# Graph network, two layers on one core: a new order of DVE's and ACT's steps in the stage between the layers

## The chip, the core and the metric

The kernel runs on one core of a Trainium2 chip. The metric is the device time of one execution in microseconds. A core has a matrix engine (PE), a vector engine (DVE), a scalar engine (ACT), a general engine that here only issues indirect DMAs (POOL) and a sequencer that issues the plain DMAs (SP). Each runs its own list of instructions in order; they wait for each other by semaphores that count upwards.

## The reference, cut to what matters

A graph of 12500 nodes with 160 features each (64 scalars, 32 vectors of three) and 212500 edges goes through two message-passing layers with a residual each:

```
h = relu(layernorm(x));  x = x + layer0(h, edge data, src, dst)   # messages summed at dst
h = relu(layernorm(x));  x = x + layer1(h, edge data, src, dst)   # messages summed at src
```

A layer makes weights for each edge with a small network from the edge's features (layer 1: `relu(edge_feature @ W_fc1) @ W_fc2`), gathers the features of the edge's other node, multiplies them with the weights and the edge's direction, and sums the messages at the node. Layer 0 divides the sums by the number of edges and applies linear maps, among them the gate `alpha * conv`.

## The kernel before, in words

The edges are sorted by their node, so that the sums become matrix products with one-hot matrices. Five stages follow each other: sorting the edges for layer 0, layer 0's messages, a stage between the layers (`middle`), layer 1's messages, and the final sums. Layer 1 needs the edges sorted by the other node, with their weights; of the 208 chunks of 1024 edges that this takes, 156 are done beside layer 0's messages and the last 52 in `middle`. The change touches `middle` alone.

`middle` does two jobs, interleaved in 104 steps. In each step it takes one **block** of 128 nodes (98 in all) and half a **chunk** of edges. Each engine has its own function `step_`, which lists its share of the step; `turns` writes out steps 0 to 7 and 96 to 103 and runs the others in a loop of four steps. `behind(n, f)` calls `f` for the block that came n steps before. `chunk(step, it, s, odd)` gives a chunk in the even steps (odd = 0) or in the odd ones, so a chunk takes a pair of steps.

A block's way: SP loads its sums of layer 0. PE turns them (`trans`), ACT moves the result (`move`, L1166), PE multiplies by the output weights (`product`, L1125) into the single bank `res`. DVE's `add_conv` (L1279 to L1291) scales this by the edge count and adds it to the node's features: L1279, L1281 and L1283 prepare the factor, L1286 is the first to read `res` and waits for PE's `mm_ready`, L1291 signals `x_done`, for which PE's next `product` waits. DVE's `node_stats` (L1303 to L1310) takes mean and variance. ACT takes the root (`root`, L1203), DVE its inverse (`inverse_root`, L1317). PE turns the node's features (`node_turn`), ACT moves them (`node_move`), PE multiplies them (`node_product`, L1142 and L1143), ACT scales them out (`finish`, L1219), SP stores them.

A chunk's way: a rank for each edge says where its row goes. DVE makes the one-hots of the edges' bins (`bin_hot`: L312, and the counts, L323), PE adds up the counts of all partitions (`counts`, L393, followed in the same function by the next chunk's hidden layer, L1076), DVE multiplies and sums (L332, L342, L351). PE makes the weights of the edges in two halves (`weights`, L465), ACT evicts them (`evict`, L1172), the second half in the odd step behind `place` (L1195). DVE adds the edge's direction, key and index (L1265 to L1271, which signals `copied`). POOL then waits for `copied`, for the evictions and for `place`, and issues eight scatter sends of 128 rows each (L1065). Every second chunk DVE also compares the edges within a partition, for two chunks at once (L359 to L381).

PE's order in a step is `trans`, `counts` (even steps), `product` of the block before, `weights`, `node_turn`, `node_product`. DVE's chunk work is all in its function `prepare`; before the change the one-hots of chunk c + 1 are made at the end of its even part:

```
rank_add(dve, r, c, s // 2, c - 1 if known >= 2 else None)
bin_hot(nc, dve, r, g, c + 1, 1 - h, c if known >= 1 else None)
```

Of the kernel before, what the change touches and what calls it, by code (L numbers as in the profile page):

```python
# [301 lines left out]
def bin_hot(nc, dve, r, g, c, s, free):  # L302

    bin_one_hot(dve, r, g, c, s, free)
    bin_count(nc, dve, r, c, s, free)


def bin_one_hot(dve, r, g, c, s, free):

    if free is not None:  # L310
        dve.wait_ge(r.prod_ready, free)
    dve.tensor_tensor(r.hot[s][:, :, :], wide(g.iota_bin[:, :], CHUNK_TILES, NBIN),  # L312
                      tall(r.hi[:, bass.ds((c + r.c0) * CHUNK_TILES, CHUNK_TILES)], CHUNK_TILES, NBIN),
                      ALU.is_equal).then_inc(r.hot_made, 1)
# [621 lines left out]
def middle(nc, t, g):  # L936
# [5 lines left out]
    def behind(lag, fn):  # L942
        def run_(step, it, s):
            if step is not None and not 0 <= step - lag < NBLK:
                return
            q = s - lag
            fn(None if step is None else step - lag, it + q // DEEP, q % DEEP)
        return run_
# [7 lines left out]
    with ExitStack() as ctx:  # L956
# [34 lines left out]
        r = rank_buffers(L1, sb, sem, g, g.ps[0], g.hi1, place, 2, NCHUNK0)  # L991
# [163 lines left out]
        @block.scalar  # L1155
        def _(act):
            def hidden_act(c, h):
                act.wait_ge(hid_ready, c + 1)
                act.activation(hT[h][:, :], hid[:, :], ACT.Relu).then_inc(hT_ready, 1)

            def move(step, it, s):
                b = it * DEEP + s
                act.wait_ge(t_ready, b + 1)
                if step is None or step >= 2:
                    act.wait_ge(mm_ready, b - 1)
                act.activation(aggT[s % 2][:, :, :], agg_bank.rearrange("p (k c) -> p k c", c=P), ACT.Copy  # L1166
                               ).then_inc(aT_ready, 1)

            def evict(c, h, odd):
                for i in PAIRS[2 * odd:2 * odd + 2]:  # L1170
                    act.wait_ge(w_ready, c * 4 + 2 * odd + 2)
                    act.activation(later[h][:, 2 * i:2 * i + 2, 0:L1.wnum].bitcast(F32),  # L1172
                                   w_bank[i][:, 0:2 * L1.wnum].rearrange("p (k c) -> p k c", k=2), ACT.Copy
                                   ).then_inc(evicted, 1)

            def prepare(step, it, s):
                w = chunk(step, it, s, 0)
                if w is not None:
                    c, h, n, known = w
                    act.wait_ge(norm, c * 2 + 2)  # L1180
                    if known >= 1:
                        act.wait_ge(inverse, c)
                    act.activation(dist[1][:, :], dist[0][:, :], ACT.Sqrt).then_inc(dist_ready, 1)
                    if known >= 1:
                        act.wait_ge(w_ready, c * 4)
                    if step is None or step < MID_STEPS - 2:
                        hidden_act(c + 1, 1 - h)
                    if known >= 2:
                        act.wait_ge(sent[h], CHUNK_TILES * 16 * n)
                    evict(c, h, 0)  # L1190
                w = chunk(step, it, s, 1)
                if w is not None:
                    c, h, n, known = w
                    act.wait_ge(r.ranked, c * 2 + 2)
                    act.activation(place[h][:, :], r.rank_f[h][:, :], ACT.Copy).then_inc(r.place_here, 1)  # L1195
                    evict(c, h, 1)

            def root(step, it, s):
                b = it * DEEP + s
                act.wait_ge(stat, b * 2 + 2)  # L1200
                if step is None or step >= 2:
                    act.wait_ge(rstd_ready, b - 1)
                act.activation(std[s % 2][:, :], mv[s % 2][:, 1:2], ACT.Sqrt, bias=g.eps[:, :]).then_inc(root_ready, 1)  # L1203

            def node_move(step, it, s):
                b = it * DEEP + s
                act.wait_ge(turn_ready, b + 1)
                if step is None or step >= 2:
                    act.wait_ge(node_mm, b - 1)
                act.activation(node_hT[s % 2][:, :, :], turn_bank[0:V0, 0:2 * P].rearrange("p (k c) -> p k c", c=P),  # L1210
                               ACT.Copy).then_inc(nT_ready, 1)

            def finish(step, it, s):
                b = it * DEEP + s
                act.wait_ge(node_mm, b + 1)
                act.wait_ge(rstd_ready, b + 1)
                if step is None or step >= DEEP:
                    act.wait_ge(stored[s], 32 * it)
                act.activation(feat[s][:, :, :].rearrange("p h c -> p (h c)")[:, 0:ns + nv], out_bank[:, 0:ns + nv], ACT.Copy,  # L1219
                               scale=rstd[s % 2][:, :]).then_inc(feat_ready, 1)  # L1220

            def step_(step, it, s):
                behind(0, move)(step, it, s)
                prepare(step, it, s)
                behind(1, root)(step, it, s)
                behind(2, node_move)(step, it, s)
                behind(3, finish)(step, it, s)
            hidden_act(0, 0)
            turns(act, MID_STEPS, DEEP, step_, upto=FULL // DEEP)

        @block.vector
        def _(dve):
# [5 lines left out]
            def prepare(step, it, s):  # L1238
                w = chunk(step, it, s, 0)
                if w is not None:  # L1240
                    c, h, n, known = w
                    dve.wait_ge(meta_here[h], 16 * (n + 1))
                    e3 = meta[h][:, :, 0:3].bitcast(F32)
                    if known >= 1:
                        dve.wait_ge(norm, c * 2)
                    dve.tensor_tensor(sq[:, :, :], e3, e3, ALU.mult).then_inc(norm, 1)
                    if s == 0:
                        same_in_partition(dve, r, c)
                        below_in_partition(dve, r, g, it)
                        count_in_partition(dve, r, it, step is None or step >= DEEP)  # L1250
                    if known >= 1:
                        dve.wait_ge(dist_ready, c)
                    dve.wait_ge(norm, c * 2 + 1)
                    dve.tensor_reduce(dist[0][:, :], sq[:, :, :], AX.X, ALU.add).then_inc(norm, 1)
                    rank_products(dve, r, c, h, known >= 1)
                    rank_reduce(dve, r, c, known >= 1)
                    rank_add(dve, r, c, s // 2, c - 1 if known >= 2 else None)
                    bin_hot(nc, dve, r, g, c + 1, 1 - h, c if known >= 1 else None)
                w = chunk(step, it, s, 1)
                if w is not None:  # L1260
                    c, h, n, known = w
                    dve.wait_ge(dist_ready, c + 1)
                    if known >= 1:
                        dve.wait_ge(copied, c)
                    dve.reciprocal(dist[2][:, :], dist[1][:, :]).then_inc(inverse, 1)  # L1265
                    if known >= 2:
                        dve.wait_ge(sent[h], CHUNK_TILES * 16 * n)
                    dve.tensor_copy(later[h][:, :, L1.key_at:L1.key_at + 1].bitcast(F32), meta[h][:, :, 3:4])
                    dve.tensor_copy(later[h][:, :, L1.idx_at:L1.idx_at + 1], meta[h][:, :, 4:5])
                    dve.wait_ge(inverse, c + 1)  # L1270
                    dve.tensor_tensor(later[h][:, :, L1.sh_at:L1.sh_at + 3].bitcast(F32), meta[h][:, :, 0:3].bitcast(F32),  # L1271
                                      dist[2][:, :].rearrange("p (k o) -> p k o", o=1).to_broadcast([P, CHUNK_TILES, 3]),
                                      ALU.mult).then_inc(copied, 1)

            def add_conv(step, it, s):
                b = it * DEEP + s
# [40 lines left out]
                dve.reciprocal(rstd[s % 2][:, :], std[s % 2][:, :]).then_inc(rstd_ready, 1)  # L1317

            def step_(step, it, s):
                prepare(step, it, s)  # L1320
                behind(1, add_conv)(step, it, s)
                behind(1, node_stats)(step, it, s)
                behind(2, inverse_root)(step, it, s)
            turns(dve, MID_STEPS, DEEP, step_, upto=FULL // DEEP)


# [702 lines left out]
```

## Time and profile before

| | us |
|---|---|
| median of 3 runs | 12156.75 |
| lowest and highest run | 12139.19, 12187.93 |
| the profiled execution | 12140.29 |
| span of its instructions | 12138.6 |
| `middle` within the span | 7760 to 8525 |

| engine | busy in the span, us | share |
|---|---|---|
| PE | 7212.3 | 59% |
| DVE | 7295.3 | 60% |
| POOL | 7128.3 | 59% |
| ACT | 4970.5 | 41% |

Busy time leaves out waits and the issue of DMAs. An engine's share over the span is a mean over five stages that are limited by different things. A timeline lists an engine's instructions by start; in brackets is the time that the engine sat idle before one, and what ended it. "Remote" stands where the semaphore's update was seen, but no instruction of the core ended close to it; "issue" where nothing that the profile shows ended the wait.

### The profile page before, as it was taken

To read this page: it belongs to the slowest core of one execution; us is meant where nothing else is said; L and a number is where in the kernel's file an instruction comes from. 1 tells how busy PE (TensorE), PEld (TensorE's weight loads), DVE (VectorE), ACT (ScalarE), POOL (GpSimd) and SP (SyncE) were. 2 spreads that over 40 slices of the span, in tenths; PEclk is the share of its full clock that TensorE was granted. 3 is DMA by queue.
4 is the path that set the end of the run, shared out by engine and by line. 5 is a ranking of instruction groups with operands and counts; after the bars stand their busy time and mean duration, and the time that the engine had idled before them with its cause. 6 is when DMAs were issued, how large, how long until landed. Compare 5 with 4: busy or idle time off the path is not lost. (4 is left out here: it accounts for less than half of the span.)

```text
span 12138.6 us, 170481 instructions
## 1 busy us (share of the span) xinstructions
PE 7212.3 (59%) x31160; PEld 4922.1 (41%) x31160; DVE 7295.3 (60%) x20980; ACT 4970.5 (41%) x16490; POOL 7128.3 (59%) x7069
## 2 busy tenths in 40 slices
PE   4444444444555555555555555577677777777778
PEld 3222222222222222222222222355667777767777
DVE  6444444444656565665665655666677777767764
ACT  2333333333333333333333333343455555555553
POOL 4666666556666666666666666555555555555550
PEclk7555555556777777777777777788888988888889
DMA  2222222223333333333333335444334444434465
GB/s 80 72 72 73 73 72 72 72 70 107 112 110 115 111 111 111 115 116 112 114 113 112 115 111 111 106 142 138 119 120 122 124 122 124 122 120 120 125 113 167
DMA packets 850560, 1315.71 MB, mean 108 GB/s; under 512 B 252608, under 2 KB 651712, under 8 KB 850368
## 3 DMA queue, kind: packets, MB, share of 16 engines
q0 software_dynamic: 337920, 667.48, 19.4%
q1 hardware_dynamic: 438416, 547.38, 14.9%
q10 hardware_dynamic: 74160, 100.15, 2.5%
q8 instruction: 22, 0.36, 0.0%
q14 instruction: 42, 0.34, 0.0%
HBM read 862.45 MB, written 914.08 MB: 146 GB/s over the span
## 5 line engine op out<-in xcount | busy, mean ns | idle before, releaser
L1425 POOL DMA_INDIRECT feat_m<-feat_tab,rows_m x3712 | 3760.9, 1013 | 2371.2 <-issue 1296.5
L1524 PE MATMUL pair<-prod_m,hot_m 128*128 128x160 f32 x14848 | 2474.9, 331 | 875.5 <-DVE prod_m L1729 798.0
L1524 PEld LDWEIGHTS pair<-prod_m,hot_m 128*128 128x128 f32 x14848 | 2355.5, 214 | 995.2 <-issue 792.8
L1557 ACT ACTIVATE prod_m<-part_m,rows_m 128x64 f32<-128x64 f32 x5568 | 1429.5, 337 | 2675.0 <-issue 1369.5
L1545 ACT ACTIVATE hot_m<-hot_m,rows_m 128x128 f32<-128x128 f32 x5568 | 1728.0, 389 | 1616.4 <-DVE hot_m L1712 1316.6
L638 POOL DMA_INDIRECT sorted_rows<-rows_e,place_e x1664 | 1643.2, 987 | 1072.9 <-ACT place_e L673 536.5
L1787 DVE SCALAR_TENSOR_TENSOR acc_m<-acc_m,same_block,pair 128x640 f32<-128x640 f32 (+1 forms) x1392 | 1129.9, 812 | 1700.9 <-remote 1038.2
L1444 POOL DMA_INDIRECT sorted_rows<-later_m,place_m x1248 | 1306.2, 1047 | 809.5 <-ACT place_m L1605 453.4
L1501 PE MATMUL pair<-prod_m,hot_m 128*128 128x449 f32 x1856 | 1066.9, 709 | 1158.0 <-DVE prod_m L1766 711.3
L1501 PE MATMUL bank<-prod_m,hot_m 128*128 128x449 f32 x1856 | 1040.8, 693 | 1106.2 <-DVE prod_m L1766 571.6
L1729 DVE TENSOR_TENSOR prod_m<-rows_m,feat_m 128x192 f32<-128x192 f32 (+2 forms) x4640 | 1293.8, 312 | 0.0
L882 PE MATMUL bank<-turned_e,fc 32*128 32x512 f32 x416 | 425.9, 1125 | 1337.4 <-DMA turned_e<-in_turned 1263.3
L1501 PEld LDWEIGHTS pair<-prod_m,hot_m 128*128 128x128 f32 x1856 | 401.4, 237 | 1704.4 <-issue 1610.9
L1501 PEld LDWEIGHTS bank<-prod_m,hot_m 128*128 128x128 f32 x1856 | 391.4, 232 | 1667.0 <-issue 1137.7
L1712 DVE SCALAR_TENSOR_TENSOR hot_m<-iota_n,base_node,rows_m 128x256 f32<-128x256 f32 x1856 | 892.6, 481 | 94.7 <-issue 82.2
L665 ACT ACTIVATE rows_e<-pair,meta_e 128x96 f32<-128x96 f32 x1664 | 486.4, 354 | 923.4 <-remote 786.4
L767 DVE COPY rows_e<-meta_e 128x24 f32<-128x24 f32 x208 | 40.8, 196 | 1316.8 <-DMA meta_e<-in_meta 1247.1
L1787 DVE SCALAR_TENSOR_TENSOR acc_m<-acc_m,same_block,bank 128x449 f32<-128x449 f32 x464 | 315.2, 679 | 793.5 <-remote 637.8
L1722 DVE TENSOR_TENSOR prod_m<-rows_m,feat_m 128x128 f32<-128x128 f32 x2784 | 714.9, 284 | 6.3 <-DMA feat_m<-feat_tab,rows_m 6.1
L882 PEld LDWEIGHTS bank<-turned_e,fc 32*128 32x128 f32 x416 | 100.9, 299 | 1375.3 <-DMA turned_e<-in_turned 1296.8
L1065 POOL DMA_INDIRECT sorted_rows<-later_c,place_c x416 | 411.0, 988 | 353.5 <-ACT later_c L1172 224.7
L465 PE MATMUL pair<-fc,hT_e 64*128 64x192 f32 x3328 | 608.2, 543 | 1.1 <-issue 1.1
(244 smaller groups left out, 9418.7 us busy)
## 6 DMA issues: line engine op xcount, KB each, us to landing
agg_tab<-acc_m ACTq DMA_DIRECT2D x928, 320.0 KB
rows_m<-sorted_rows SPq DMA_DIRECT2D x928, 229.0 KB
agg_tab<-acc_m ACTq DMA_DIRECT2D x928, 224.5 KB
rows_m<-sorted_rows SPq DMA_DIRECT2D x928, 197.0 KB
feat_m<-feat_tab,rows_m POOLq DMA_INDIRECT x3712
turned_m<-in_turned ACTq DMA_DIRECT2D x159, 256.0 KB
agg_s<-agg_tab SPq DMA_DIRECT2D x98, 320.0 KB, 2.7
sorted_rows<-rows_e,place_e POOLq DMA_INDIRECT x1664
```

The source lines that it names most:

```text
L465: return pe.matmul(out, hT[h, k % HALF * P:(k % HALF + 1) * P], g.w2[l.n][h, :], start=True, stop=True)
L638: pool.indirect_dma_start(out=g.sorted_rows[0], out_offset=bass.IndirectOffsetOnAxis(ap=place[s][:, k:k + 1], axis=0), in_=rows[s][:, k, : ...
L1425: pool.indirect_dma_start(out=feat[s % RING][:, k, :], out_offset=None, in_=g.feat_tab[l.n], in_offset=bass.IndirectOffsetOnAxis(ap=rows[s ...
L1444: pool.indirect_dma_start(out=g.sorted_rows[1], out_offset=bass.IndirectOffsetOnAxis(ap=place[h][:, k:k + 1], axis=0), in_=later[h][:, k, ...
L1501: mm = pe.matmul(out[:, 0, :], hot[s % l.hot_bufs][:, k, 0, :], prod[s % prods][:, k, 0:l.agg], start=(k == 0), stop=(k == ST_TILES - 1))
L1524: mm = pe.matmul(dst, hot[s % l.hot_bufs][:, k, q, :], rhs, start=(k == 0 and col == 0), stop=(k == ST_TILES - 1), skip_group_check=True)
L1545: ins = act.activation(hot[s % l.hot_bufs][:, k, 1 + q, :], hot[s % l.hot_bufs][:, k, 0, :], ACT.Copy, scale=rows[s % HELD][:, k, l.sh_at ...
L1557: ins = act.activation(prod[s % prods][:, k, at:at + S0], part[s % 2][:, k, 0:S0], ACT.Copy, scale=rows[s % HELD][:, k, l.sh_at + m:l.sh_a ...
L1712: dve.scalar_tensor_tensor(hot[s % l.hot_bufs][:, :, 0, :], wide(g.iota_n[:, :], ST_TILES, P), g.base_node[:, bass.ds(u, 1)], rows[s % HEL ...
L1722: return dve.tensor_tensor(out_p[:, :, pcol:pcol + 64 * d].rearrange("p k (q c) -> p k q c", q=2)[:, :, :, 0:32], w[:, :, wcol:wcol + 64]. ...
L1729: return dve.tensor_tensor(out_p[:, :, pcol:pcol + 32 * d * n].rearrange("p k (m c) -> p k m c", m=n)[:, :, :, 0:32], w[:, :, wcol:wcol + ...
L1787: dve.scalar_tensor_tensor(half(acc[q]), half(prev), same, res[s % l.res_bufs], ALU.mult, ALU.add).then_inc(acc_ready, 1)
```

## The change

Three things change place in `middle`; no operation is added or taken away.

- DVE's step takes the block of the step before (`add_conv`, `node_stats`) first, and then the chunk's share (`prepare`).
- The one-hots of the next chunk move from the end of the chunk's even part to the end of its odd part.
- ACT's step begins with the root, of the block two steps behind; before, it was that of one step behind and stood after `prepare`.

```diff
@@ -1220,9 +1220,9 @@
             def step_(step, it, s):
+                behind(2, root)(step, it, s)
                 behind(0, move)(step, it, s)
                 prepare(step, it, s)
-                behind(1, root)(step, it, s)
                 behind(2, node_move)(step, it, s)
                 behind(3, finish)(step, it, s)
@@ -1255,7 +1255,6 @@
                     rank_add(dve, r, c, s // 2, c - 1 if known >= 2 else None)
-                    bin_hot(nc, dve, r, g, c + 1, 1 - h, c if known >= 1 else None)
                 w = chunk(step, it, s, 1)
@@ -1271,6 +1270,7 @@
                                       ALU.mult).then_inc(copied, 1)
+                    bin_hot(nc, dve, r, g, c + 1, 1 - h, c if known >= 1 else None)
@@ -1317,9 +1317,9 @@
             def step_(step, it, s):
-                prepare(step, it, s)
                 behind(1, add_conv)(step, it, s)
                 behind(1, node_stats)(step, it, s)
+                prepare(step, it, s)
                 behind(2, inverse_root)(step, it, s)
```

## Rows read from the trace of the kernel before

**Rows 1.** Stage table: stretch, length; busy of PE, PEld, DVE, ACT, POOL; clock; DMA.
```profile
7760.00:8525.00 765.00, 563.99 (x2813) 400.66 (x2813) 510.23 (x1645) 288.31 (x755) 411.00 (x416) 0.81 0.43 134
```

**Rows 2.** Waits, 7900 to 8400: who <- whom: us in total, times, longest.
```profile
POOL sorted_rows L1065 <- ACT later_c L1172: 144.5, 35, 4.9
...
DVE cnt_c L1286 <- remote: 63.8, 26, 4.1
```

**Rows 3.** POOL's timeline, 8099 to 8132: start, us, line, idle before.
```profile
8111.42 0.96 POOL L1065 DMA_INDIRECT sorted_rows<-later_c,place_c  x1 [4.69 <-ACT later_c L1172]
...
8120.84 0.96 POOL L1065 DMA_INDIRECT sorted_rows<-later_c,place_c  x1 [0.30 <-issue]
8125.49 0.96 POOL L1065 DMA_INDIRECT sorted_rows<-later_c,place_c  x1 [3.69 <-ACT later_c L1172]
```

**Rows 4.** PE's timeline, same stretch, neighbours of one line merged.
```profile
8109.27 0.87 PE L1142 MATMUL pair<-node_s,node_hT_c 64*128 64x160 f32 x2 [2.81 <-ACT feat_c L1219]
...
8111.72 0.29 PE L393 MATMUL bank<-bin_count_c,upper_bf 128*128 128x100 bf16 x1
...
8113.73 2.35 PE L1125 MATMUL pair<-w_out,aggT_c 128*128 128x161 f32 x8
...
8119.29 1.34 PE L1125 MATMUL pair<-w_out,aggT_c 128*128 128x161 f32 x8 [0.47 <-DVE x_sb L1291]
8120.56 1.03 PE L465 MATMUL pair<-fc,hT_c 64*128 64x224 f32 x8
...
8124.22 0.21 PE L393 MATMUL bank<-bin_count_c,upper_bf 128*128 128x100 bf16 x1
...
8125.23 1.26 PE L1125 MATMUL pair<-w_out,aggT_c 128*128 128x161 f32 x8
8126.42 1.03 PE L465 MATMUL pair<-fc,hT_c 64*128 64x224 f32 x8
```

**Rows 5.** DVE's timeline, same stretch.
```profile
8104.84 0.18 DVE L1265 RECIPROCAL dist_c<-dist_c 128x8 f32<-128x8 f32 x1
...
8105.06 0.19 DVE L1271 TENSOR_TENSOR later_c<-meta_c,dist_c 128x24 f32<-128x24 f32 x1
...
8111.29 0.18 DVE L1246 TENSOR_TENSOR sq_c<-meta_c 128x24 f32<-128x24 f32 x1 [0.29 <-issue]
...
8114.92 0.99 DVE L312 TENSOR_TENSOR bin_hot_c<-iota_bin,hi 128x800 bf16<-128x800 bf16 x1
...
8123.24 0.28 DVE L1286 TENSOR_SCALAR cnt_c<-pair,cnt_c 128x1 f32<-128x1 f32 x1 [1.72 <-remote]
...
8125.49 0.22 DVE L1246 TENSOR_TENSOR sq_c<-meta_c 128x24 f32<-128x24 f32 x1
...
8128.11 0.99 DVE L312 TENSOR_TENSOR bin_hot_c<-iota_bin,hi 128x800 bf16<-128x800 bf16 x1
...
8130.56 0.13 DVE L1279 TENSOR_SCALAR cnt_c<-agg_c 128x1 f32<-128x1 f32 x1
...
8131.32 0.28 DVE L1286 TENSOR_SCALAR cnt_c<-pair,cnt_c 128x1 f32<-128x1 f32 x1
```

**Rows 6.** ACT's timeline, same stretch.
```profile
8123.66 0.97 ACT L1172 ACTIVATE later_c<-pair 128x448 f32<-128x448 f32 x2
...
8129.99 0.98 ACT L1172 ACTIVATE later_c<-pair 128x448 f32<-128x448 f32 x2 [2.74 <-remote]
```

**Rows 7.** The sends, by tile: min/median/max ns, first and last start in us.
```profile
L1065 POOL DMA_INDIRECT sorted_rows<-later_c,place_c x416: 954/960/1737, 7786.1 to 8517.2; - x139
```

**Rows 8.** Table by stretch, columns as in rows 1; the granted clock is third from last.
```profile
8116.00:8123.00 7.00, 6.46 (x41) 4.48 (x40) 4.43 (x18) 1.98 (x5) 4.58 (x5) 1.00 0.45 147
...
8110.00:8116.00 6.00, 6.00 (x19) 4.42 (x18) 5.14 (x14) 3.10 (x8) 3.67 (x4) 0.50 0.53 161
```

**Rows 9.** Timelines of PE and of DVE near the stage's end, 8474 to 8500.
```profile
8480.53 0.29 PE L393 MATMUL bank<-bin_count_c,lower_bf 128*128 128x100 bf16 x1
...
8487.36 0.99 DVE L332 TENSOR_TENSOR bin_prod_c<-bin_hot_c,bank 128x800 f32<-128x800 bf16 x1 [7.43 <-remote]
```

## The prediction, made before the changed kernel ran

> **What bounds the kernel now.** The table by stage comes first: the stage between the layers lasts from 7760 to 8525 us, 765 us of a span of 12138.6, and no engine is busy through it: PE 564, DVE 510, POOL 411, ACT 288 us [rows 1]. So something there goes round in a circle of waits. A change confined to it can move the whole by a per cent or two.
>
> The view of waits, for 7900 to 8400, names the circle's ends [rows 2]. POOL waits 144.5 us in 35 places for ACT's eviction of a chunk (35 chunks lie in these 500 us). DVE waits 63.8 us in 26 places at L1286, the line that takes a block's product, and the view says "remote": a signal that no nearby end of an instruction explains.
>
> One chunk in the timelines shows what "remote" is. POOL starts a burst of eight scatter sends at 8111.42; the last begins at 8120.84, 0.30 us behind the one before it, and ends at 8121.80 [rows 3]. PE runs a block's product to 8119.29 + 1.34 = 8120.63 and the second half of the chunk's weights to 8121.59 [rows 4], but DVE starts L1286 at 8123.24 only, 2.6 us after the product's end and 11.82 us after the burst's first send [rows 5]. ACT's eviction starts at 8123.66, 2.1 us after the weights' end, ends at 8124.63 [rows 6], and POOL's next burst begins 0.86 us later, at 8125.49 [rows 3]. So what PE ends late in a burst reaches the others only when the burst is over. Earlier in a burst it is milder: weights that end at 8127.45, 1.96 us into a burst, are taken up at 8129.99, 2.54 us late [rows 4, 6]. The circle is: burst, PE's held signals, ACT's move and eviction, next burst. In this example it takes 14.07 us. On average: the 416 sends are 52 bursts from 7786.1 to 8517.2; less the last burst's 7 x 1.26 us, 722.3 us for 51 periods, **14.16 us** each [rows 7].
>
> **The change, part by part.** No instruction is added or removed; two lines of DVE's step, one call of ACT's and one of DVE's change place. Steps come in pairs: in the even step DVE takes a chunk's counts and ranks, in the odd step its last share (L1265 to L1271), whose semaphore `copied` POOL waits for first.
>
> *DVE takes the block first.* The chunk's last share now stands behind L1286 and the block's statistics of the odd step; before, it stood ahead of them and `copied` came long before the eviction. L1286 of the odd step waits for the even block's product, which PE issues late in the burst. I keep it at 11.82 us after the first send, since PE's order is unchanged; earlier and later are rivals below. From L1286 to the end of the statistics is 8125.49 - 8123.24 = 2.25 us, the share is 8105.06 + 0.19 - 8104.84 = 0.41 us [rows 5], POOL's start 0.86 us: 11.82 + 2.25 + 0.41 + 0.86 = **15.34 us**. ACT's eviction is ready at 8124.63 - 8111.42 = 13.21 us, and with the root ahead of the move some tenths later; `copied` at 14.48 is now last. Cost: (15.34 - 14.16) x 51 = **60 us**. Behind POOL's wait nothing but its own sends is queued, and these are the period. SP's load of the next meta block waits for `copied` too, but two steps later, and is for a chunk two ahead: nothing.
>
> *The next chunk's one-hots in the odd step.* L312 and L323 take 8130.56 - 8128.11 = 2.45 us [rows 5] and now run behind `copied`, from 0.86 us before a burst's first send to 1.59 after it. PE's counts wait for them, and behind these in PE's queue stand the next hidden layer and the product that DVE's L1286 of the even step needs. DVE is there 0.76 us after the one-hots (8130.56 to 8131.32 [rows 5]), at 2.35. PE's chain from counts to product took 8124.22 to 8126.49, 2.27 us, at best and 8111.72 to 8116.08, 4.36 us, at worst [rows 4]: a **new wait in each even step**, to 3.9 or 6.0 us, and if the signal of the quick one is 2.54 us late, to 6.4. It is covered as long as DVE reaches the odd L1286 by 11.82. From the even one it needs 2.25 + 2.62 (L1246 to L312, 8125.49 to 8128.11) + 0.76 = 5.6 us; every second chunk has the comparison within partitions as well (8111.29 to 8114.92, 3.63): 6.6 us [rows 5]. From 3.9: 9.5 and 10.5, covered. From 6.0 to 6.4: 0 to 0.2 us late in the short chunk, 0.8 to 1.2 in the long one, 0.55 us on average, x 51 = 28 us. The ends are 0 (a wait added gains nothing) and 28; the trace has both kinds of PE chain, so I take the middle, **14 us**.
>
> On the clock: after 2.81 us of idle PE the granted clock in 8110 to 8116 is 0.50, in 8116 to 8123, with PE busy throughout, 1.00; these are the 1.2 and the 2.4 GHz level, and the 4.36 and the 2.27 us chain lie in the one and at the other [rows 4, 8]. The Trainium skill's page "TensorE: Matmul & The Clock Gate", section "What's actually happening", has the throttled clock as the default that activity releases, which speaks against this part, as it makes PE wait ahead of the product. By that rule alone the upper end, 28 us, would be the one to take, and the sum 88 us.
>
> *ACT's root two steps behind.* ACT no longer waits for DVE's statistics of the same step. Its next wait is for PE's held signals, which end when they end: 0 gained. One root, a single column, comes ahead of the move; `copied` covers it by 14.48 - 13.21 = 1.27 us. *DVE's inverse root last in the step:* it needs a root that ACT takes at the head of its step; 0.
>
> Sum: 60 + 14 = **74 us**. On the profiled execution's own 12140.3 us that is 12214; its time lies 16 us below the median of the runs, 12156.75, so the forecast is 12231 (own range 12217 to 12245).
>
> **The rivals.** *Faster: the hold goes.* DVE's waits at L1286 are meant to vanish in the odd step. If POOL's later burst no longer covers the odd product, DVE sets the pace: 14.16 - 63.8/35 = 12.34 us of its own, plus the even step's 3.9 - 2.35 = 1.55: 13.89, x 51 that is 14 us less, 12143. To be faster by 0.5% the period must fall below 12.97, so most of the even wait must be covered too; with all of it, 12.34 us gives 12064. For it: 26 waits at L1286 are there to take. Against: PE has the same work to do inside a burst.
>
> *Little change: the odd product gets out.* If in half of the chunks the even block's product, now issued earlier by up to the one-hots' 2.45 us, reaches DVE before the hold, these keep 14.07 and the rest take 15.34: 14.7, +28 us, 12185. Against it: PE must first do the even product, weights, transposes and a second product inside the burst.
>
> *Much slower: the even product is held as well.* At 8487.36 DVE starts L332 after 7.43 us of "remote"; PE's count had ended at 8480.82, 6.5 us before [rows 9]. If the even product's signal waits for the end of the burst (11.82), then the odd L1286 comes 5.6 to 6.6 us later and POOL 2.25 + 0.41 + 0.86 = 3.52 us after that: 21 to 22 us, about 6.2 more for each such chunk. One in four: 79 us on top of the sum, 12310; half: 12389. Against it: that count ended in two bursts that almost touched; early in a lone burst the delay was 2.54.
>
> **How the numbers follow.** A measurement of this kernel tells about 0.5%, 61 us, from no change: below 12096 and above 12218. Forecast 0.47; little change 0.22; faster 0.18, of which 0.10 below 12096; much slower 0.13. Nearly all of the forecast's own range lies above 12218, and I leave 0.07 of it below. Slower 0.40 + 0.13 = 0.53; same 0.07 + 0.22 + 0.08 = 0.37; faster 0.10. The range from 12130 to 12310 leaves out most of the faster case and the worse half of the much slower one, under 0.2.
>
> **What would show it.** Right: the stage 60 to 80 us longer and the rest unchanged; POOL's waits end on DVE's L1271 and no longer on ACT's L1172; L1286 waits in both kinds of step; burst to burst 15.3 us or more. The 11.82 us step is wrong if the odd L1286 starts earlier after a burst's first send; the cover is wrong if the even L1286 starts later than 6.4 us after it. The forecast falls if POOL still waits for ACT, or if the stage gets shorter.

## The result, and the profile after

Over 12 runs each the kernel after takes 12214.08 us in the median and the kernel before 12151.89: a ratio of 1.005, with a 95% interval from 1.0037 to 1.0063. The profiled execution takes 12202.28 us, against 12140.29: 62 us more. The forecast was 74 us more and 12231 us.

The table by stage of the kernel after, with the columns of [rows 1], and its sends by tile, as in [rows 7]:

```profile
7746.00:8574.00 828.00, 585.88 (x2813) 415.38 (x2813) 501.83 (x1645) 279.57 (x755) 401.36 (x416) 0.78 0.40 124
```

```profile
L1065 POOL DMA_INDIRECT sorted_rows<-later_c,place_c x416: 957/963/1778, 7772.4 to 8565.9; - x139
```

The stage is 63 us longer than in [rows 1], with the same instructions. From the first send to the first send of the last burst, 8565.9 less 7 x 1.27, it takes 784.6 us: 15.38 us for each of 51 periods in place of 14.16, and 1.22 x 51 is 62 us. Outside the stage two differences cancel: the first send comes 13.7 us earlier than in [rows 7], and from the last send to the end of the span (12200.5) it is 3634.6 us in place of 3621.4, 13.2 longer. What made them isn't settled; among four other versions of the kernel below, run on one chip, the first send lies anywhere from 7636.8 to 7658.0.

The waits of the kernel after from 7900 to 8400, as in [rows 2]:

```profile
POOL sorted_rows L1065 <- DVE later_c L1270: 163.2, 29, 6.2
DVE cnt_c L1286 <- PE pair L1125: 99.0, 34, 3.8
...
PE bank L393 <- DVE bin_count_c L323: 84.3, 29, 3.8
```

POOL now waits for the chunk's share (L1270, the line that was L1271), and only in three places (17.8 us) still for ACT's eviction. The rows on L1286 and L393 are the two new waits of the even step: PE's counts wait for the one-hots, and DVE then for the product behind these counts. One period in the timelines of POOL, DVE, PE and ACT shows it (start, length, line, idle before):

```profile
8021.47 0.96 POOL L1065 DMA_INDIRECT sorted_rows<-later_c,place_c  x1 [6.19 <-DVE later_c L1270]
...
8030.36 0.96 POOL L1065 DMA_INDIRECT sorted_rows<-later_c,place_c  x1 [0.30 <-issue]
8036.64 0.96 POOL L1065 DMA_INDIRECT sorted_rows<-later_c,place_c  x1 [5.32 <-DVE later_c L1270]
...
8020.34 0.18 DVE L1270 TENSOR_TENSOR later_c<-meta_c,dist_c 128x24 f32<-128x24 f32 x1
8020.47 0.99 DVE L312 TENSOR_TENSOR bin_hot_c<-iota_bin,hi 128x800 bf16<-128x800 bf16 x1
...
8027.07 0.28 DVE L1286 TENSOR_SCALAR cnt_c<-pair,cnt_c 128x1 f32<-128x1 f32 x1 [3.46 <-issue]
...
8033.22 0.28 DVE L1286 TENSOR_SCALAR cnt_c<-pair,cnt_c 128x1 f32<-128x1 f32 x1 [0.83 <-remote]
...
8035.53 0.19 DVE L1270 TENSOR_TENSOR later_c<-meta_c,dist_c 128x24 f32<-128x24 f32 x1
...
8023.05 0.22 PE L393 MATMUL bank<-bin_count_c,lower_bf 128*128 128x100 bf16 x1 [3.62 <-DVE bin_count_c L323]
...
8024.86 2.17 PE L1125 MATMUL pair<-w_out,aggT_c 128*128 128x161 f32 x8
...
8029.61 1.26 PE L1125 MATMUL pair<-w_out,aggT_c 128*128 128x161 f32 x8
...
8034.28 0.98 ACT L1172 ACTIVATE later_c<-pair 128x448 f32<-128x448 f32 x2
```

The odd product ends at 8030.87 and L1286 starts at 8033.22: held for 2.35 us, to 11.75 us after the burst's first send, as before (11.82 in [rows 5]). From there to the end of the share it is 2.50 us, and 0.92 to the next burst: 15.17 us. The next period is a long one, with the comparison within partitions; here DVE itself is late, and its odd L1286, 12.5 us after the first send, waits for nothing:

```profile
8042.57 0.28 DVE L1286 TENSOR_SCALAR cnt_c<-pair,cnt_c 128x1 f32<-128x1 f32 x1 [3.76 <-PE pair L1125]
...
8049.15 0.28 DVE L1286 TENSOR_SCALAR cnt_c<-pair,cnt_c 128x1 f32<-128x1 f32 x1
```

Short periods of about 15.2 us alternate with longer ones, of 15.3 to 16.3, through most of the stage. Three periods take 16.8 to 17.0 us. In these POOL stands still for 2.24 us between the first send and the second, so that the last one starts 10.8 us after the first in place of 8.9, and L1286 is held until 2.6 to 2.8 us after that. The first of them, with its burst from 7988.49 (the odd product ends at 7999.04):

```profile
7999.28 0.96 POOL L1065 DMA_INDIRECT sorted_rows<-later_c,place_c  x1 [0.30 <-issue]
8002.04 0.28 DVE L1286 TENSOR_SCALAR cnt_c<-pair,cnt_c 128x1 f32<-128x1 f32 x1 [2.31 <-remote]
```

So the hold moved with the burst here although nothing was edited for it. In the kernel before, the same three bursts have this pause too, but their odd products end 8.2 to 9.6 us after the first send and are taken up 0.8 us later, ahead of the last one.

The granted clock, third from last, in two stretches of the table by stage:

```profile
8029.00:8035.00 6.00, 4.53 (x32) 3.53 (x32) 4.32 (x15) 3.95 (x11) 1.94 (x2) 1.00 0.51 154
8041.00:8043.00 2.00, 2.00 (x8) 1.64 (x9) 0.28 (x1) 0.00 (x0) 1.39 (x3) 0.50 0.20 63
```

The second lies in PE's chain from counts to product (8038.24 to 8042.53), which runs at the lower of the two levels; ahead of these counts PE had stood still for 2.96 us.

### The profile page after: what moved, and what is told of

The parts are those of the page before. It is cut to its first block and busy times, and to the rows that moved or that the text cites. A ratio compares the mean times of both kernels' runs of the same rounds, so it can differ in the third digit from the quotient of the medians.

```text
span 12200.5 us, 170503 instructions
## 1 busy us (share of the span) xinstructions
PE 7202.4 (59%) x31160; PEld 4941.6 (41%) x31160; DVE 7291.4 (60%) x20980; ACT 4962.4 (41%) x16490; POOL 7138.9 (59%) x7069
## 3 DMA queue, kind: packets, MB, share of 16 engines
q1 hardware_dynamic: 438416, 547.38, 14.8%
## 5 line engine op out<-in xcount | busy, mean ns | idle before, releaser
L1501 PE MATMUL pair<-prod_m,hot_m 128*128 128x449 f32 x1856 | 1033.5, 689 | 1147.7 <-DVE prod_m L1766 620.5
L465 PE MATMUL pair<-fc,hT_e 64*128 64x192 f32 x3328 | 606.2, 541 | 1.5 <-ACT rows_e L667 1.5
```

Of the source, the lines that this page charges most:

```text
L465: return pe.matmul(out, hT[h, k % HALF * P:(k % HALF + 1) * P], g.w2[l.n][h, :], start=True, stop=True)
L1501: mm = pe.matmul(out[:, 0, :], hot[s % l.hot_bufs][:, k, 0, :], prod[s % prods][:, k, 0:l.agg], start=(k == 0), stop=(k == ST_TILES - 1))
```

## The experiments

All periods below are worked out as above, from first and last send. Ratios are to the kernel before, run beside each kernel on the same chip.

**One part at a time.** The theory was that of the prediction: the chunk's share behind the block makes the whole difference through PE's held signals, the one-hots add a little, the root nothing.

*The one-hots back in the even step, the rest as after.*

```diff
+                    bin_hot(...)    # even part, behind rank_add
-                    bin_hot(...)    # odd part, behind the share
```

> The changed kernel with the one-hots of the next chunk back at the end of the chunk's even part; block first and ACT's root stay. Theory (the circle through copied: burst of sends, PE's signals held until its end, odd L1286, statistics, the chunk's share, next burst): the even wait at L1286 goes, the period stays at 11.8 + 2.25 + 0.41 + 0.86 = 15.3 us, about 60 us over the kernel before (ratio 1.005), POOL still waits for L1270. Rival (the even step's new wait sets the time): back to the kernel before, ratio 1.000, period 14.2.

Measured: 1.0055, 1.004 to 1.0071; period 14.94. The waits, 7900 to 8400:

```profile
POOL sorted_rows L1065 <- DVE later_c L1271: 146.3, 29, 5.5
```

By the time, the share behind the block is enough for all of the loss. The period says less: it is 0.78 us longer than the 14.16 of the kernel before, 40 us over the stage, where the kernel after has 62, and the 15.3 that was expected holds only in the middle of the stage (15.1, with the odd L1286 at 11.7 us). The trace is that of the fastest of the six executions, 34 us under their median, so time and period are not from the same one.

One period of this run takes 25.3 us. An even block's product ends at 7852.84, a burst begins at 7854.70, and DVE takes the product up only 12.75 us into it:

```profile
7867.45 0.28 DVE L1286 TENSOR_SCALAR cnt_c<-pair,cnt_c 128x1 f32<-128x1 f32 x1 [13.42 <-remote]
```

That is what the rival "much slower" describes. It came once in 51 periods here; in the kernel after no period is longer than 17.0 us.

*Only the one-hots moved, the rest as before.*

```diff
-                    bin_hot(...)    # even part, behind rank_add
+                    bin_hot(...)    # odd part, behind the share
```

> The kernel before with the one-hots alone moved to the odd part, behind the share; chunk first, block second, ACT's root as before. Theory (POOL's circle through the held signals and ACT's eviction sets the pace): DVE's wait at the odd L1286 shrinks from 1.8 us a chunk to about nothing as the one-hots fill it, but L1286 still starts 11.8 us after a burst's first send, the period stays 14.1 to 14.4 and the time within 0.3% of the kernel before. Rival (DVE sets the pace and its 1.8 us at the odd L1286 are lost time): 1.8 x 51 = 93 us less, ratio 0.992.

Measured: 1.0038, 1.0025 to 1.0051; period 14.71. Both expectations missed. The waits over the same stretch, and one period in the timelines of PE, ACT and POOL:

```profile
ACT later_c L1172 <- remote: 160.9, 27, 8.5
POOL sorted_rows L1065 <- ACT later_c L1172: 159.2, 33, 6.5
```

```profile
7922.90 0.96 POOL L1065 DMA_INDIRECT sorted_rows<-later_c,place_c  x1 [5.50 <-ACT later_c L1172]
...
7927.53 1.03 PE L465 MATMUL pair<-fc,hT_c 64*128 64x224 f32 x8
...
7934.60 1.86 PE L465 MATMUL pair<-fc,hT_c 64*128 64x224 f32 x8 [3.16 <-ACT later_c L1172]
...
7933.57 0.98 ACT L1172 ACTIVATE later_c<-pair 128x448 f32<-128x448 f32 x2 [6.69 <-issue]
7936.51 0.98 ACT L1172 ACTIVATE later_c<-pair 128x448 f32<-128x448 f32 x2 [0.50 <-PE pair L465]
...
7938.33 0.95 POOL L1065 DMA_INDIRECT sorted_rows<-later_c,place_c  x1 [5.03 <-ACT later_c L1172]
```

The loss comes by another way. The later one-hots delay PE's even step, so that the first half's weights end 5.7 us into the burst; ACT evicts them 5.0 us after that, when the burst is over. The second half's weights need the banks that this frees, and start behind it. So the first half is held too, and the period is 15.43 us. Sixteen of the 51 periods, of 15.4 to 16.3 us, are like this one; most others take about 14.5. In [rows 4, 6] the first half was 1.96 us into its burst and 2.54 late.

*After, with the odd share ahead of the block again.*

```diff
+                share(step, it, s)         # odd part without the one-hots
                 behind(1, add_conv)(step, it, s)
                 behind(1, node_stats)(step, it, s)
                 prepare(step, it, s)       # even part
+                next_hots(step, it, s)
```

> The changed kernel with the chunk's last share (reciprocal, copies, direction) ahead of the block in the odd step; the one-hots stay at the odd step's end. Rival (copied alone is the cost): POOL waits for ACT's eviction again, period 14.1 to 14.4, ratio 1.000. Theory: copied is early, but DVE and PE go round in a second circle: odd L1286, statistics 2.25, one-hots 2.45, PE's counts to product 2.3 to 4.4, even L1286 to odd L1286 5.6 to 6.6, share 0.41, together 13 to 16 us; so only a part comes back, period 14.6 to 15.3, ratio 1.002 to 1.005.

Measured: 1.0047, 1.003 to 1.0063; period 14.95. POOL waits for ACT again, and yet the period is nearly that of the first of these runs:

```profile
DVE cnt_c L1293 <- PE pair L1125: 103.4, 29, 3.8
...
POOL sorted_rows L1065 <- ACT later_c L1172: 160.6, 34, 5.8
```

(L1293 is the line that was L1286.) It waits up to 3.8 us in the even step, and in the odd one DVE comes late: the circle through DVE and PE is as long as the one through `copied`.

*Only ACT's root moved.*

```diff
+                behind(2, root)(step, it, s)
                 behind(0, move)(step, it, s)
                 prepare(step, it, s)
-                behind(1, root)(step, it, s)
```

> The kernel before with ACT's root alone changed: two steps behind and at the head of ACT's step. Theory: ACT loses its wait for DVE's statistics and waits for PE's held signals in its place; period 14.1 to 14.4, ratio 0.998 to 1.002. Rival (ACT's waits for DVE are on the path): faster by up to 1 us a chunk, 50 us, ratio 0.996.

Measured: 1.0003, 0.9993 to 1.0014; period 14.08. No effect, as expected.

**Is it the burst that holds PE's signals?** The theory: yes. The rival: PE is late for a reason of its own.

*Two more sends in each burst, to a table that nothing reads.*

```diff
+                for k in range(2):
+                    pool.indirect_dma_start(out=g.spare_rows, ..., in_=later[s][:, k, :]).then_inc(sent[s], 16)
```

(Left out: the waits for `sent` count ten sends a burst in place of eight.)

> The kernel before, with two more sends at the end of each burst (the same rows once more, to a table that nothing reads). Theory: the burst is 2.5 us longer and PE's late signals are held that much longer: the odd L1286 starts at T0 + 14.3 in place of 11.8, the period grows from 14.16 to about 16.7, 129 us in all, ratio 1.0107. Rival A (the signals are late for a reason of PE's own): L1286 stays at T0 + 11.8, the eviction ends at 13.2 as before, the burst's end at 12.9 is covered, ratio 1.000 to 1.001.

Measured: 1.0106, 1.0085 to 1.0127; period 16.62. PE, POOL's first and tenth send, and DVE (L1291 is the line that was L1286) in one period:

```profile
7890.77 0.96 POOL L1066 DMA_INDIRECT sorted_rows<-later_c,place_c  x1 [4.78 <-ACT later_c L1177]
...
7902.30 0.96 POOL L1070 DMA_INDIRECT spare_rows<-later_c,place_c  x1 [0.30 <-issue]
...
7898.18 1.34 PE L1130 MATMUL pair<-w_out,aggT_c 128*128 128x161 f32 x8 [0.46 <-DVE x_sb L1296]
...
7905.25 0.28 DVE L1291 TENSOR_SCALAR cnt_c<-pair,cnt_c 128x1 f32<-128x1 f32 x1 [5.08 <-remote]
```

The product ends at 7899.52 and is taken up 5.73 us later, 14.48 us after the first send and 2.95 after the start of the last one. The rival falls. In many later periods the product itself ends early enough to pass (7.6 us after the first send), and it is the second half's weights that are held: ACT's eviction of them starts at about 14.4, and the period is about the same.

*Ahead of the last send POOL waits until ACT has evicted the next chunk's second half.*

```diff
                 for k in range(CHUNK_TILES):
+                    if k == 7:    # not for the last chunk
+                        pool.wait_ge(evicted, c * 4 + 8)
                     pool.indirect_dma_start(
```

> The kernel before; ahead of the last of its eight sends POOL waits until ACT has evicted the second half of the next chunk, so that POOL is silent from the seventh send's end (8.5 to 9.1 us after the first) until then, with no work of its own that could touch another engine. Theory (PE's signals are held only while sends follow each other closely): they come through about 1.3 us after the seventh send's end or as soon as they are issued, the odd L1286 starts at about T0 + 10, the eviction ends at about 11.5, the last send follows at 11.9 and the next burst at 13.2: period 13.1 to 13.6 in place of 14.16, 30 to 55 us less, ratio 0.995 to 0.998. Rival A (the signals are late for a reason of PE's own): the eviction ends at 13.2 as before, the last send begins at 13.6 and the next burst at 14.9: 36 us more, ratio 1.003, L1286 at T0 + 11.8.

Measured: 1.0003, 0.999 to 1.0016; period 14.15. POOL's seventh and eighth send, PE and DVE (L1289 was L1286) of the burst that begins at 7920.90:

```profile
7928.50 0.96 POOL L1068 DMA_INDIRECT sorted_rows<-later_c,place_c  x1 [0.30 <-issue]
7933.68 0.96 POOL L1068 DMA_INDIRECT sorted_rows<-later_c,place_c  x1 [4.22 <-ACT later_c L1175]
...
7926.86 1.84 PE L1128 MATMUL pair<-w_out,aggT_c 128*128 128x161 f32 x8 [3.88 <-DVE x_sb L1294]
...
7931.39 0.28 DVE L1289 TENSOR_SCALAR cnt_c<-pair,cnt_c 128x1 f32<-128x1 f32 x1 [2.53 <-remote]
```

L1289 starts 10.5 us after the first send, 2.89 after the start of the last of seven close ones: the hold moves with the burst, by one send. On the time the theory missed: the eighth send, now behind the eviction, gives back the 1.3 us that the earlier release gains.

*The kernel after with the same wait.*

> The kernel after, with the same wait ahead of the last send. Theory: the odd L1286 starts as soon as DVE is there, T0 + 10.6 to 11.3 in the short chunks and 12.5 in the long ones; copied comes at 13.3 to 14.0 and 15.2, and the next burst 0.86 later, so the period is about 15.1, ratio to before about 1.004, and the odd L1286 no longer waits. Rival A: L1286 still waits until T0 + 11.8 and the eviction ends at 13.4 to 14.0, the last send begins at about 14.2 and the next burst at 15.5 or later: ratio 1.006 or more.

Measured: 1.0042, 1.0027 to 1.0056; period 15.17, as the theory had it.

*A memset of POOL as the pause, in the kernel before and in the kernel after.*

```diff
+                    if k == 7:
+                        pool.memset(idle[:, :], 0.0)    # 128x2048 f32
                     pool.indirect_dma_start(
```

(Left out: each memset waits for the one before it, and one runs ahead of the first burst.)

> The kernel before, with a POOL memset of some 2.2 us (2048 columns at the 758 ns that 644 take in the trace of before) ahead of the last of the eight sends. Theory (PE's signals are held while sends follow each other closely): the seventh send ends 8.5 to 9.1 us after the first; about 1.3 us later, inside the pause, the odd product's signal comes through, so the odd L1286 starts at about T0 + 10.0 to 10.5 in place of 11.8. Where the second half's weights end before 10.5 too (about half of the chunks of before), ACT evicts in the pause and the period falls to some 12.9; where they end later they are held until 1.4 us after the last send, about 13.5, and the period grows to 15.9. On the whole between 0.996 and 1.003, and the two kinds of chunk are seen apart. Rival A (the signals are late for a reason of PE's own): L1286 stays at T0 + 11.8, the period at 14.16, ratio 1.000. Rival B (the hold lasts to the last send whatever lies between): L1286 at T0 + 14, period 16.4, ratio 1.009.

> The kernel after, with the same pause ahead of the last send. Theory: the odd L1286 comes as soon as DVE is there (T0 + 10.6 to 11.3 in the short chunks, 12.5 in the long ones) in place of 11.8 and 12.5: the period falls from 15.4 by 0 to 1.2, to about 15.0; ratio to before about 1.0035. Rival A (PE's own lateness): unchanged, 1.005. Rival B (held to the last send): L1286 at T0 + 14, period 17.5, ratio 1.014.

Measured: 0.9999 (0.9986 to 1.0012) and 1.01 (1.0066 to 1.0134); periods 13.85 and 16.30. In the first, periods of about 12.9 and of 15 alternate, the two kinds that the theory names, but its odd L1286 (L1293 in these two runs) mostly starts when DVE is free, at 11.6 or 12; the second misses the theory and lies between the two rivals' figures. The pause wasn't a clean one, as POOL and DVE of the second run show:

```profile
7911.08 1.83 POOL L1070 MEMSET idle_c<- 128x2048 f32 x1
...
7910.41 2.60 DVE L1317 TENSOR_SCALAR node_h_c<-x_sb,mv_c 128x160 f32 x1
```

DVE's L1317, the last step of `node_stats` (L1310 in the kernels before and after, 0.30 us there), ends with the memset. So these two runs say nothing on the hold; it is read from the runs with ten sends and with the wait.

**Versions that might beat both.** *ACT's move behind the eviction in the odd steps.*

```diff
+                if s % 2:
+                    prepare(step, it, s)
                 behind(0, move)(step, it, s)
-                prepare(step, it, s)
+                if s % 2 == 0:
+                    prepare(step, it, s)
```

> The kernel before, with ACT's move behind the place and the eviction in the odd steps. Theory (ACT's move, held as the eviction is, stands in the circle ahead of it): the eviction ends about 0.5 us earlier after the first send, the period falls from 14.16 to about 13.7, 25 us, ratio 0.998. Rival (the move, now 1.2 us later, delays PE's next product and with it the next odd one, which is held anyway): 1.000, the eviction ends where it did.

Measured: 1.0025, 1.0012 to 1.0039; period 14.91. A miss for both. Periods of 14.0 and of 16.4 us alternate. In a long one the first half's weights are done 3.4 us into the burst that starts at 7855.26, and ACT takes them up 8.2 us later:

```profile
7857.66 1.03 PE L465 MATMUL pair<-fc,hT_c 64*128 64x224 f32 x8
...
7866.87 0.98 ACT L1172 ACTIVATE later_c<-pair 128x448 f32<-128x448 f32 x2 [9.33 <-remote]
```

*POOL waits in the burst for PE's signal that the next chunk's weights are done, ahead of the eighth send, or ahead of the seventh.*

```diff
+                    if k == 7:    # or 6; not for the last chunk
+                        pool.wait_ge(w_ready, c * 4 + 8)
                     pool.indirect_dma_start(
```

> The kernel before; ahead of the last of its eight sends POOL waits for PE's signal that the second half of the next chunk's weights is done (not for ACT's eviction of it). Theory (signals are held until 2.9 us after the start of the last of a row of close sends: 14.4 with ten, 11.8 with eight, 10.5 with seven): all that PE has issued comes through at T0 + 10.4 where the weights are done by then; the last send runs beside ACT's move and eviction, which end at 11.8, and the next burst starts 0.86 later: period 12.7, in chunks whose weights end at 10.4 to 11.2 up to 13.5; 35 to 75 us less, ratio 0.994 to 0.997. Rival (ACT's eviction is held again by the last send, as it also needs signals while POOL sends): it ends at T0 + 13.5 to 14.5, period 14.4 or more, ratio 1.001 to 1.004.

> The same, with the wait ahead of the seventh send. Theory: release at T0 + 9.2 or when the weights are done (8.3 to 10.3 in most chunks), two sends behind it, 2.5 us, beside the eviction; the next burst starts at release + 2.6 to 2.9: period 12.0 (no less than DVE's own 12.3) to 13.2, 50 to 90 us less, ratio 0.993 to 0.996; DVE should then no longer wait long at L1286. Rival: what ACT and DVE need after the release is held again by the two sends, until 2.9 us after the start of the last: the eviction ends at release + 5.6, period 14.8 or more, ratio 1.002 to 1.006.

Measured: 0.9985 (0.9975 to 0.9995) and 1.0019 (1.0008 to 1.003); periods 13.97 and 14.73. The first beats both kernels, by little; its ratio lies between those of theory and rival, and so misses both. The second comes out at the near edge of its rival (1.002 and 14.8 us). Two of the first one's bursts, by their first and last sends, with ACT:

```profile
7928.98 0.95 POOL L1068 DMA_INDIRECT sorted_rows<-later_c,place_c  x1 [0.93 <-issue]
...
7940.33 0.96 POOL L1068 DMA_INDIRECT sorted_rows<-later_c,place_c  x1 [2.42 <-PE pair L465]
7941.60 0.96 POOL L1068 DMA_INDIRECT sorted_rows<-later_c,place_c  x1 [0.31 <-issue]
...
7956.66 0.96 POOL L1068 DMA_INDIRECT sorted_rows<-later_c,place_c  x1 [6.51 <-PE pair L465]
7957.92 0.96 POOL L1068 DMA_INDIRECT sorted_rows<-later_c,place_c  x1 [0.30 <-issue]
...
7931.95 0.98 ACT L1175 ACTIVATE later_c<-pair 128x448 f32<-128x448 f32 x2 [1.74 <-PE pair L465]
7939.53 0.98 ACT L1175 ACTIVATE later_c<-pair 128x448 f32<-128x448 f32 x2 [1.85 <-PE pair L465]
7952.03 0.98 ACT L1175 ACTIVATE later_c<-pair 128x448 f32<-128x448 f32 x2 [7.95 <-remote]
```

The first period is 12.62 us, as the theory has it (12.7): the eighth send at 7940.33 runs beside what follows. In the second, ACT takes up the first half only at 7952.03, 10.4 us into the burst; the second half follows it and the period is 16.3. With the wait ahead of the seventh send the two kinds are 13.0 and 17.9 us. What is won on the second half is lost on the first.

## Why the prediction came out as it did

*What bounds the stage* held: a circle through POOL's burst and PE's held signals. The runs with ten, eight and seven close sends put the odd L1286 at 14.48, 11.75 and 10.5 us after the first.

*The share behind the block* held as a mechanism: POOL waits for it, and 15.34 us were forecast, 15.17 measured in the short period. Its price is known less well. The run with this part and the root alone loses some 65 us by the time, 40 by the period of its trace; the forecast was 60. ACT's cover is smaller than the 1.27 us forecast: in the period shown its eviction ends at 8035.26, 0.46 us ahead of the share.

*The one-hots* were right in kind and low in size. "The trace has both kinds of PE chain, so I take the middle" is the step that failed: with PE waiting for the one-hots in each even step, the quick chain didn't come any more, and most were slow (counts from 8023.05, product to 8027.03, 3.98 us here; up to 4.3 elsewhere). By the rule of the Trainium skill's page "TensorE: Matmul & The Clock Gate", section "What's actually happening", the upper end of 28 us was due; the trace agrees with the rule (0.50 in the stretch from 8041), and not with that end. DVE is late by 0 and 0.7 us by turns, 0.35 on average where 0.27 was taken and 0.55 was the end, since the signal of the even product was not late in this kernel (0.04 us, from 8027.03 to 8027.07, and 0.04 to 0.12 in the other chunks), where up to 2.54 had been allowed for.

*The sum*: 15.34 + 0.27 is 15.61 us a period, and the first 48 periods average 15.61. That this fits so well is partly luck: the share came out shorter than forecast, DVE's lateness longer, and the three periods of 16.8 to 17.0 stood in no term. The mean over all 51 is 15.38, as the last three take 14.1, 10.5 and 10.9 us. The sum compared unlike things there: a period from the steady part with 14.16, a mean that holds such a short end too (11.2, 16.8 and 10.4 us in the kernel before; without them it is 14.25). That is the 12 us between 74 and 62. It puts the median 3 us under the forecast's own range, and 4 us under the 12218 from which the prediction called a result slower. By its own bounds, which were laid around three runs, the time falls under "same", which had 0.37; over twelve runs each the interval of the ratio leaves no doubt that the change costs something.

*Whether the parts add* isn't settled. The prediction gave the one-hots 14 us on top of 60. By the times, the one-hots alone cost 0.4%, some 45 us, the share (with the root) 0.55%, both together 0.5%, no more than the larger. By the periods of the traces it is 28 and 40 us alone, and 62 together, which leaves 22 for the one-hots on top of the share. The traces say that the two work in different ways: alone, the one-hots cost by holding the first half's weights, and so ACT's eviction; in the kernel after, POOL mostly waits for the share, which comes behind that eviction, and the one-hots cost by DVE's lateness. The prediction had priced the even step's cover only for DVE and the product, and hadn't asked what the delay does to the first half's weights, the next thing in PE's queue. The rival "much slower" had the even product held instead; that came once, in the run with the share and the root alone.

*The root* cost nothing, as forecast. *The faster rival* falls by the odd L1286 in the kernel after and in the run with the one-hots alone moved: in both it starts no earlier than about 11.6 us after the first send through the middle of the stage, whatever DVE does ahead of it.

## What to carry to other kernels

Where an engine issues bursts of indirect sends, lay the burst's start and end over the timelines before pricing a new order: what mattered here was whether a signal is issued early in a burst or late, not how busy the engines are. A wait that a new order removes is worth only what the next-latest condition leaves: ask for each of the starts that POOL waits for. Test the parts of a change one at a time: here two of three each cost a large part of the whole, by different ways. And compare the time of a part with the period in its trace before adding parts up, since here the two did not agree.

## What was not expected of the hardware

The trace also records when a semaphore is updated. In the burst of [rows 3], what PE finishes from 8118.8 to 8122.9 (L1116, L1125, L465, L1135 and L1143) is updated between 8123.05 and 8123.41, one after the other in PE's order; updates of the sends' own semaphores crowd into the same time. Earlier in a burst single signals come through: those of the first half's weights in ten bursts of the kernel before, 8010 to 8150, at 4.3 to 4.5 or at 5.8 us after the first send, though the weights end at 2.0 to 5.6. Which one comes through, and what in the burst holds the others, no run here settles. In the periods shown with seven, eight and ten close sends the hold ends 2.4 to 2.95 us after the start of the last one; in the one period of 25.3 us it ended 3.9 us after.

A memset of POOL held one of DVE's instructions: in the two runs with the memset, the last step of `node_stats` (L1317 there) took 2.60 us beside it in place of 0.30. It was over 0.6 us 30 and 28 times of 98 in these two runs, and never in the kernels before and after (where it is L1310). The two steps ahead of it, L1310 and L1313 in these runs, took their usual 0.33 and 0.18 us beside a memset. The Trainium skill's page "SBUF — State Buffer", section "SBUF: two separate sides", says that GpSimd and some operations of DVE take a shared pair of ports as an exclusive lock for a whole instruction, which whoever starts first gets. The trace agrees that one waits for the other: each of these long L1317 ends 0.10 us after a memset does. On who goes first it doesn't: in the run on the kernel after, all 28 had started 0.58 to 0.81 us ahead of the memset, beside the send before it, and still ended behind it. What held them from their start isn't shown.
